# A two-layer vision tower, attention layer 2 and FFN layer 3: queries, keys and values made for half the images at a time, the second half's between the attention steps of the first

### What is the reference?

```
# layer 2: attention with two score sets, 12 heads of 16 channels, over the 25 tokens of an image
q = (x @ Wq) -> 2 sets x 12 heads ; k = (x @ Wk) -> 2 sets x 12 heads ; v = x @ Wv -> 12 heads
out = softmax(q0 k0 / 4) v - exp(lambda) * softmax(q1 k1 / 4) v
out = out @ Wo + bo

# layer 3: attention whose q, k, v come from a dense product plus gated low-rank adapters
probs   = softmax(x @ Wg.T + bg)                  # 8 experts
combine = probs kept at its two largest, else 0   # the gates
h  = x @ A + ba                                   # 8 experts x rank 16 = 128 columns
hw = h * combine[expert]
qkv = x @ Wqkv.T + bqkv + 2 * (hw @ Bm + combine @ bb)
out = softmax(q k / 4) v @ Wproj.T + bproj        # 12 heads
```

### What was edited?

Half 0 alone is made ready for attention; half 1's values, queries and keys are PE instructions placed between the scores of groups 0 to 3. Layer 2's values use 65 rows of `xpb` and the split's tail 128 rows (its lower 64 filled with zeros once), so that no product has 64 rows. ACT now takes out most query and key jobs and copies the values flat to `v_f`; POOL places them from there in `v_bd`, 16 copies of 32x192 per half, each waiting for the one before. POOL also makes the low parts of x and adds the two score sets (`add_sets`), which DVE did. `keep_busy` has one matmul per step, from step 4 on, and fewer beside the transposes. In layer 3 the adapters are made token-major together with the logits, DVE multiplies them by the gates there (`adapt`), PE turns the product, and the values' product is apart. The four instructions with `expert_rows` are gone.

The diff, cut to its core (waits on earlier stages partly left out):

```diff
-            values(range(G), [(xpa, wv1a), (xpb[0:CB], wv1b)], True, True).then_inc(v_ready, 1)
...
-            for n_job, (kind, stack) in enumerate(QK_ORDER):
...
-                split_product(2 * (n_job % 2), wqk_hi[:, cols], wqk_lo[:, cols], wqk_tail[:, cols]).then_inc(qk_ready, 1)
+            to_channels(2, 4, range(4))
+            pe.wait_ge(ch_act, 2)
+            first_v = [(xpa, wv1a), (xpb[0:CB + 1], wv1b)]
+            values(0, 0, first_v, 0)
+            values(0, 0, first_v, 1).then_inc(v_ready, 1)
...
+            for job in range(4):
+                split_job(0, job)
+            to_channels(2, 4, range(4, TT))
+            pe.wait_ge(qk_dve, 1)
+            split_job(0, 4)
+            pe.wait_ge(qk_act, 1)
+            split_job(0, 5)
...
+            pe.wait_ge(v_flat, 2)
+            pe.wait_ge(qk_act, 4)
+            pe.wait_ge(qk_dve, 2)
+            scores(0, 0, slots1)
+            pe.wait_ge(ch_dve, 2)
+            values(0, 1, first_v, 0)
+            values(0, 1, first_v, 1).then_inc(v_ready, 1)
+            split_job(1, 0)
+            split_job(1, 1)
+            scores(0, 1, slots1)
+            pe.wait_ge(qk_act, 5)
+            split_job(1, 2)
+            pe.wait_ge(qk_act, 6)
+            split_job(1, 3)
+            scores(0, 2, slots1)
+            pe.wait_ge(v_flat, 4)
+            turn(0, 0)
+            pe.wait_ge(qk_act, 7)
+            split_job(1, 4)
+            pe.wait_ge(qk_act, 8)
+            split_job(1, 5)
+            scores(0, 3, slots1)
+            turn(0, 1)
+            times_v(0, 0)
+            late_steps(0, slots1, wo1a, wo1b)
...
+            adapters(range(4))
+            to_channels(3, 0, range(4, TT))
+            pe.wait_ge(ch_act, 5)
+            pe.wait_ge(ch_dve, 3)
+            adapters(range(4, G)).then_inc(logits_ready, 1)
...
+            for job in range(3):
+                product(0, job, wqkva, xpa, True, False)
+            pe.wait_ge(summed, 12)
+            keep_busy(7, 4, 384)
...
+            pe.wait_ge(gates_ready, 2)
+            turn_gates(0)
+            pe.wait_ge(hw_ready, 1)
+            turn_adapted(0)
+            pe.wait_ge(gT_dve, 1)
+            for job in range(3):
+                product(0, job, wqkvb, xpb, False, False)
+            turn_gates(1)
+            pe.wait_ge(hw_done, 1)
+            pe.wait_ge(hw_ready, 2)
+            for job in range(3):
+                product(0, job, wbm, hwT, False, True).then_inc(qk_ready, 1)
+            turn_adapted(1)
...
+            for k in range(3):
+                mm = values(1, 0, second_v, k)
+            mm.then_inc(v_ready, 1)
+            pe.wait_ge(qk_act, 12)
+            pe.wait_ge(qk_dve, 3)
+            scores(1, 0, slots2)
...
+            whole_product(0)
+            scores(1, 1, slots2)
+            whole_product(1)
+            scores(1, 2, slots2)
+            pe.wait_ge(v_flat, 6)
+            turn(1, 0)
+            pe.wait_ge(qk_act, 13)
+            whole_product(2)
+            scores(1, 3, slots2)
+            turn(1, 1)
+            times_v(1, 0)
+            pe.wait_ge(qk_act, 15)
+            for k in range(3):
+                mm = values(1, 1, second_v, k)
...
+            late_steps(1, slots2, wp2a, wp2b)
```

```diff
# in times_v, on PE
+                if g % 4 == 0:
+                    pe.wait_ge(v_placed, 32 * call + 16 * (g // 4) + 16)
# on POOL
+            def place_values(call, n):
...
+                for i in range(IG):
+                    for h in range(HQ):
...
+                        pool.tensor_copy(dst, src).then_inc(v_placed, 1)
+                        pool.wait_ge(v_placed, 32 * call + 16 * n + HQ * i + h + 1)
...
+            low_parts(0)
+            place_values(0, 0)
+            low_parts(1)
+            add_sets(0)
+            place_values(0, 1)
+            for g in range(1, G):
+                add_sets(g)
             rsqrt(2)
+            place_values(1, 0)
+            place_values(1, 1)
             rsqrt(3)
# on ACT, layer 2
+            for job in (1, 2, 3, 5):
+                split_out(0, job)
+            act.wait_ge(ch_dve, 2)
+            high_parts(1)
+            exp_out(0, 0)
+            values_out(0, 1)
+            split_out(1, 0)
+            split_out(1, 1)
+            exp_out(0, 1)
+            split_out(1, 2)
+            exp_out(0, 2)
+            p1T_out(0, 0)
+            split_out(1, 3)
+            split_out(1, 4)
+            exp_out(0, 3)
+            p1T_out(0, 1)
+            o_out(0, 0)
+            split_out(1, 5)
+            late_steps(0)
# exp_out, in layer 2 from group 2 on, waits for POOL's sum of two groups before
+                if call == 0 and g >= 2:
+                    act.wait_ge(p1_ready, g - 1)
```

More of the change, by code:

```diff
@@ L516, in keep_busy, with to_channels @@
                     pe.matmul(ps[:, bank, 0:width], ident, w1a[:, 0:width] if width > 128 else ident, start=True, stop=True)
[L518 to L522 removed]
+            def to_channels(layer, first, tiles):
+                for t in tiles:
                     n = rows(t)
                     at = 128 * (t % 4)
[L525 to L526 removed]
+                    if layer and t in (0, 2):
+                        keep_busy({2: 3, 3: 3}[layer], 2)
                     if layer:
@@ L752, in _ @@
             keep_busy(2, 10, 384)
[L754 to L759, removed]
-                return mm
[L762 to L768, removed]
@@ new lines, in values, with scores @@
+            def values(call, n, terms, k):
+                for g in range(4 * n, 4 * n + 4):
+                    out = ps[:, V_BANKS[call][n][(g % 4) // 2], 256 * (g % 2):256 * (g % 2) + C]
+                    x, w = terms[k]
+                    mm = pe.matmul(out, padded(x, g), w, start=(k == 0 and g % 2 == 0), stop=(k == len(terms) - 1), skip_group_check=True)
+                return mm
+            def scores(call, g, slots):
+                if g >= 2:
+                    pe.wait_ge(s1_shifted, G * call + g - 1)
+                for bank, slot, row, stack in slots:
+                    for i in range(IG):
+                        tok = GT * g + N * i
+                        keys = k_bd[row:row + 64, stack, :, tok:tok + N]
+                        at = tok - HALF * (g // 4)
+                        mm = pe.matmul(ps[32 * i:32 * i + 32, 2 * (g % 2) + bank, 4 * N * slot:4 * N * slot + 4 * N],
+                                       qT[row:row + 64, stack, g // 4, at:at + 32], keys, start=True, stop=True)
+                mm.then_inc(s1_ready, 1)
@@ new lines, in late_steps @@
+            def late_steps(call, slots, wa, wb):
+                for step in range(4, G + 3):
+                    if step < G + 2:
+                        keep_busy(2 * (step % 2), 1, 384)
+                    if step < G:
+                        if step == 4:
+                            pe.wait_ge(qk_act, [10, 14][call])
+                        scores(call, step, slots)
+                    if step <= G + 1:
+                        turn(call, step - 2)
+                    times_v(call, step - 3)
@@ new lines, in _, with adapters @@
+            pe.wait_ge(qk_act, 7)
[6 more added lines that the diff above has]
+            late_steps(0, slots1, wo1a, wo1b)
+            to_channels(3, 0, range(4))
+            pe.wait_ge(ch_act, 4)
+            def adapters(gs):
+                for g in gs:
+                    pe.matmul(adapter_out(g), padded(xpa, g), wag2a, start=(g % 3 == 0), stop=False, skip_group_check=True)
+                    mm = pe.matmul(adapter_out(g), padded(xpb[0:CB + 1], g), wag2b, start=False, stop=True, skip_group_check=True)
+                return mm
```

508 lines of the change are left out of this document (265 added, 243 removed).

### What does the profiler show before the change?

The page is one execution under the profiler, slowest core; times in us unless marked ns, Lnnn a source line. Parts: engine busy times, 40 slices in busy tenths (PEclk is TensorE's granted clock), DMA queues, the critical chain, the costliest instruction groups (busy, mean ns, idle before and its releaser), DMA issues.

```text
span 388.1 us, 6492 instructions
## 1 busy us (share of the span) xinstructions
PE 346.5 (89%) x2616; PEld 264.4 (68%) x2616; DVE 179.0 (46%) x517; ACT 95.4 (25%) x230; POOL 74.0 (19%) x81
## 2 busy tenths in 40 slices
PE   5999975997979999999999579997999899979992
PEld 4763343876479999999999355674577767636672
DVE  0024479485712121111111482467998741657555
ACT  1024347423001101111111010461322110633220
POOL 9200000028133373444422120000000200000001
PEclk9999999799889999999999955599899996989997
DMA  8998000001025868999970400000000000000002
GB/s 303 317 303 246 12 0 2 2 29 36 0 52 165 276 219 261 295 301 293 297 254 21 137 1 0 0 0 3 2 2 3 3 0 2 0 2 2 2 1 65
DMA packets 11928, 37.92 MB, mean 98 GB/s; under 512 B 1783, under 2 KB 5751, under 8 KB 11666
## 3 DMA queue, kind: packets, MB, share of 16 engines
q1 hardware_dynamic: 9978, 33.56, 27.3%
q0 software_dynamic: 1920, 3.93, 3.5%
HBM read 34.30 MB, written 3.19 MB: 97 GB/s over the span
## 4 chain that ended last, share of the span: by engine, by line
PE 73%; DVE 16%; DMA 4%; ACT 2%; issue 2%; POOL 2%; SPq 0%; POOLq 0%; DVEq 0%
PE ps L729 9%; PE ps L516 7%; PE ps L717 6%; PE ps L716 6%; PE ps L758 6%; PE ps L546 5%; PE ps L805 4%; PE ps L766 3%; PE ps L587 3%; DMA xs<-x_rows,from_row 2%; PE ps L563 2%; PE ps L564 2%; PE ps L783 2%; PE ps L627 1%; PE ps L816 1%
## 5 line engine op out<-in xcount | busy, mean ns | idle before, releaser
L449 POOL TENSOR_TENSOR rstd<-veps,neg_half 128x2 f32<-128x2 f32 (+1 forms) x16 | 10.6, 663 | 231.1 <-DVE veps L1174 231.1
L717 PE MATMUL ps<-xgb,w1u 65*128 65x128 f32 x240 | 47.4, 279 | 0.0
L716 PE MATMUL ps<-xga,w1t 128*128 128x128 f32 x240 | 47.4, 279 | 0.0
L516 PE MATMUL ps<-w1a,consts 128*128 128x384 f32 x116 | 45.7, 529 | 0.0
L1280 DVE COPY ys<-ps 128x192 f32<-128x192 f32 x20 | 7.2, 358 | 79.7 <-PE ps L729 79.7
L729 PE MATMUL ps<-w1t,hid 128*128 128x192 f32 x240 | 42.2, 326 | 0.0
L996 ACT ACTIVATE hid<-ps 128x768 f32<-128x768 f32 x20 | 16.2, 811 | 94.3 <-PE ps L717 94.3
L729 PEld LDWEIGHTS ps<-w1t,hid 128*128 128x128 f32 x240 | 38.6, 190 | 0.0
L716 PEld LDWEIGHTS ps<-xga,w1t 128*128 128x128 f32 x240 | 37.3, 195 | 0.0
L717 PEld LDWEIGHTS ps<-xgb,w1u 65*128 65x128 f32 x240 | 37.3, 195 | 0.0
L479 POOL DMA_INDIRECT y_rows<-ys,to_row x20 | 19.8, 991 | 60.0 <-DVE ys L1280 59.7
(11 more groups left out here) (224 smaller groups left out, 579.8 us busy)
## 6 DMA issues: line engine op xcount, KB each, us to landing
w1t<-in_wt SPq DMA_DIRECT2D x20, 960.0 KB
w1u<-in_wu SPq DMA_DIRECT2D x20, 240.0 KB
pat<-in_pat SPq DMA_DIRECT2D x6, 496.0 KB, 6.8
w1a<-in_w1a SPq DMA_DIRECT2D x1, 1322.0 KB
y<-y_rows SPq DMA_DIRECT2D x6, 192.0 KB, 3.4
w1b<-in_w1b SPq DMA_DIRECT2D x1, 835.2 KB
x_rows<-x_tok SPq DMA_DIRECT2D x3, 192.0 KB, 2.0
out<-x_tok SPq DMA_DIRECT2D x6, 96.0 KB, 1.7
```

The costliest lines, as they stand in the source:

```text
L516: pe.matmul(ps[:, bank, 0:width], ident, w1a[:, 0:width] if width > 128 else ident, start=True, stop=True)
L716: pe.matmul(out, w1t[:, b, 128 * k:128 * k + 128], xga[:, j % 2, :], start=True, stop=False)
L717: mm = pe.matmul(out, w1u[0:CB + 1, b, 128 * k:128 * k + 128], xgb[:, j % 2, :], start=False, stop=True)
```

### What were the times without the change?

| | |
|---|---|
| median of 3 runs | 389.29 us (388.86 to 392.42) |
| profiled execution, span | 388.1 us |
| profiled execution, own time outside its span | not given apart; the median is 1.2 us above the span |
| PE busy | 346.5 us, 89% of the span |
| DVE busy | 179.0 us, 46% |
| ACT busy | 95.4 us, 25% |
| POOL busy | 74.0 us, 19% |

### What was predicted before the run?

PE was taken to set the time, partly with idle filler work, and the preparations to stand in series. Span 388.1 - 11.0 (layer 2) - 12.9 (layer 3) = 364.2, plus 1.2 outside the span: 365.4 us, range 357 to 378.

### What happened to the run time?

New time over old: 0.924, so faster.

| | before | changed |
|---|---|---|
| time, median (range) | 390.74 us (388.86 to 392.42, 4 runs) | 360.97 us (360.54 to 361.62, 4 runs) |
| span and mean clock of the profiled execution | 388.1 us, 0.924 | 359.5 us, 0.951 |

The ratio is 0.924 (95%: 0.919 to 0.929). The forecast was 365.4 us, range 357 to 378; the span fell by 28.6 us where 23.9 were forecast. The changed kernel, timed again later, gave 364.2 us (361.2 to 366.5), 0.936 (0.928 to 0.943). Where a batch had a run far above the others of its kernel (over 1.5% above the fastest), the ratios leave it out.

A forecast was written before the change was run, and what follows sets the result against it.

The forecast's parts named there:

- Layer 2, first scores -19.5: Layer 2's preparation: with only half 0 made ready, first scores start at 243.3 instead of 262.8 us, 19.5 us earlier.
- Scores 0 to 4, +7.2: Layer 2, first scores to scores 4: 21.9 us instead of 14.7, with POOL's 7.0 us placement between two sums.
- +1.0 for the clock: Layer 2: half clock for 3.4 us after PE idles during POOL's placement, costing 1.0 us (0 to 3).
- +1.5 for the port: Layer 2: DVE's scaling of `e1` is slowed twice beside POOL's placement, costing 1.5 us (0 to 3).
- Tail of layer 2, -1.2: Layer 2 from scores 4 to the end: 25.4 us instead of 26.6, PE's step falling from 4.49 to 3.85.
- Layer 3, first scores -15.5: Layer 3's preparation: first scores start at 329.1 instead of 344.6 us, 15.5 us earlier.
- To scores 4 +4.4: Layer 3, first scores to scores 4: 16.1 us instead of 11.7, PE waiting a us for POOL's placement.
- Tail -3.3: Layer 3's tail, 23.7 us of PE work before: five steps lose 0.65 us each, 3.3 us less.
- Clock of layer 3, +1.5: Layer 3's preparation: eight more transposes and short waits lower the clock, costing 1.5 us (0 to 4).
- rival 1: POOL's placement is the bound: slower by 1% at 0.97 us a copy, chance 0.07; gain just eaten, 0.04.
- Rival 2: Clock stays low through layer 2's steps, with fillers halved and PE waiting for POOL: +13, 378 us, chance 0.09.
- Rival 3: Layer 3's half gives little: the -15.5 returns as +10 instead of +4.4, 371 us, chance 0.15.

The follow-up runs named there:

- the portions: Changed kernel with POOL's 16 copies for layer 2's second half split into four portions, one behind each of the first four sums: 356.28 us, ratio 0.914.
- fillers in the gap: Changed kernel with six unread `keep_busy` matmuls of 384 columns in PE's wait ahead of layer 2's second turn, `turn(0, 1)`: 364.68 us, ratio 0.937.

### Why was the prediction right, and where its sizes were off?

The mechanism and the sign were right: both layers' scores start earlier, part of it comes back as a longer way to scores 4, and POOL's placement is the new serial piece. Of its signs of being wrong, one did show: a half clock after 245 us, the 6.5 us from 259.8. The forecast had reckoned with 3.4 us of it behind the same wait, and it cost little, so this sign was too strict. By its steps, the tails taken from scores 4 to the start of the last projection's second product (304.28, 380.56; now 290.61, 351.99):

- Layer 2, first scores -19.5: measured -21.1 (13.4 for 34.5 us), or 2.8 less where the clock rises at 237.4. The forecast had the rise in the middle of the jobs, and the executions fall on both sides of its 15.0 us: 13.4 and 16.1. Which of the two came is luck as far as the prediction goes. The price of 0.65 a product, and the excess put on alternating row counts, were right: the old kernel with equal rows shows it, 7.4 us together with the tails of the jobs.
- Scores 0 to 4, +7.2, with +1.0 for the clock and +1.5 for the port: +9.7 forecast, 23.7 - 14.7 = +9.0 measured. `turn(0, 1)` started 19.4 us behind the first scores, forecast 19.0 and 20.5 with the port's term; scores 4 came 4.3 us behind it, forecast 2.9 and 3.9 with the clock's. The copies are 6.4 for 7.0, and 6.84 with the one that met DVE. The port took 1.0 on POOL, the longer sum and the longer copy; the Trainium skill's exclusive lock ("SBUF — State Buffer", section "SBUF: two separate sides") agrees with these rows: once POOL's copy alone is stretched, once DVE's scaling and POOL's sum behind it. The forecast had DVE's stretched both times. The clock took about 1, by the comparison with the portions.
- Tail of layer 2, -1.2: measured -0.5 (26.3 for 26.8). The late step is 3.85 as forecast, but three `turn`s wait for POOL's sum, 1.31, 0.93 and 0.72 us. The old set sums on DVE cost 0.54; the new ones on POOL, 1.0, stand on the same path ahead of these `turn`s. The end of the low stretch lies in this tail too: it is 0.4 us shorter with the portions (25.9 for 26.3).
- Layer 3, first scores -15.5 (the -0.25 is in it, and the sum has it once): measured -15.7, from the end of layer 2's projections (24.6 for 40.3). To scores 4 +4.4: 15.7 for 11.7, +4.0. The forecast had PE wait a microsecond for the first placement; it ended at 318.46 + 6.53 = 324.99, and `times_v` began at 325.13, 0.2 us behind the `turn` before it. Tail -3.3: -3.2, from 24.3 to 21.1 us.
- Clock of layer 3, +1.5: measured 0. The stretch that ran at 0.69 is at 1.00. The Trainium skill's "TensorE: Matmul & The Clock Gate", Part 4, by which transposes don't count, would have had the dip come here; the trace doesn't show it, though eight `keep_busy` records and the first products stood between the transposes.

Layer 2 in all -12.6 (forecast -11.0), layer 3 -14.9 (forecast -12.9), and 1.0 us ahead of both, in stages that the diff doesn't touch: together 28.5 of the 28.6 us that the span fell. Of layer 3's miss of 2.0, the clock's term is 1.5. The 1.0 us ahead is nothing that the change did: `xpa` starts at 228.28 us in the old kernel and at 227.01 in the old kernel with equal rows, at 227.24 and 226.54 in the two traces of the changed one. So 1 us of the hit or miss is chance.

Of rival 1, the slope is shown and the point isn't reached: 0.30 us more a copy cost 15 to 18 us, so the change would break even at 0.40 + 0.30 x 27/16 = 0.9 a copy, by that line; the prediction had said 0.9. Rival 2 wasn't met, but one edit away from it (fillers in the gap) it was. Rival 3 fell: the way to scores 4 grew by 4.0 us, not by 10, and layer 3's alternation alone is worth 9 to 12 us.

Four parts were undone: 7.4 us for the rows, 5 to 9 for layer 2's order (without its highest run), 9 to 12 for layer 3's, 6 to 9 for the fillers. They come to 28 to 38 us, against a gain of 25 to 30 in the two timings, so they are not shares of it that add up. They were measured in different surroundings, and the clock is in more than one of them: the order's price in layer 3 holds 5.9 us of it. Each part is shown to count; how the gain divides among them is not. What else stays open: why the clock rises at 232 us in one execution and at 237 in another, and what the split into halves alone, without the new order, is worth.

### What carries over to other kernels?

Independent work put between the steps of a dependent chain pays twice when the engine's clock depends on its work: it fills the wait, and it keeps the steps after the wait at full clock. Look for the new serial piece that such an order makes: here 16 copies in one block between two small sums, worth 5 us of the way to scores 4 and cured by cutting the block into four. A filler or a moved wait may just move the stretch at 1.2 GHz, to a worse place even (with the gap filled, a span of 365.1 us for 361.5): look at the clock of the whole layer behind the edit, not at the filled place.

### What did the runs show of the hardware that was not expected?

- At 1.2 GHz fp32 products of 192 columns cost 0.64 us each when 128 and 65 rows alternate, and 0.94 when it is 128 and 64. In the old kernel's trace the clock stayed at 1.2 GHz over all 15.0 us of the latter. Without products of 64 rows it rose 3.5 us behind the start of the values (old kernel with equal rows), and 3.6 or 9.5 us behind it (the two traces of the changed kernel).
- The rise came at one of two places, about 232 or 237 us, in nine executions with equal PE instructions ahead of it, and the first scores moved by 2.8 us with it. The changed kernel's time spreads further (361.2 to 366.5 in one batch), which no trace explains.
- POOL's copy of 32 partitions by 192 elements takes 0.34 or 0.35 us in the rows of the doubled copies of layer 2's first half, whether it crosses partitions (12 of 16) or not, and 0.78 where DVE's scaling of `e` runs beside it. The wait for its own end brings it to 0.40 a copy; a doubled copy without that wait adds 0.30.
